# Fp8 weights of the last feed-forward measured in the first one, rounded in the second cross-attention and parked in DRAM, with the first self-attention reordered

**Profile.** The page is one execution under the profiler, slowest core; times in us unless marked ns, Lnnn a source line. Parts: engine busy times, 40 slices in busy tenths (PEclk is TensorE's granted clock), DMA queues, the critical chain, the costliest instruction groups (busy, mean ns, idle before and its releaser), DMA issues. The chain is left out here.

```text
span 2644.0 us, 40521 instructions
## 1 busy us (share of the span) xinstructions
PE 2175.0 (82%) x15645; PEld 1845.0 (70%) x15664; DVE 1568.0 (59%) x3050; ACT 1223.2 (46%) x3183; POOL 762.8 (29%) x820
## 2 busy tenths in 40 slices
PE   5999998378888885599978799999999999525876
PEld 5888888367777765477767688889989888412443
DVE  3455555546566654777756555554554555586677
ACT  3455544256666653443433244444444444253366
POOL 2222222566566651144430111111111122100011
PEclk8899999689999987699989799999999999856999
DMA  3000000200000001500010032122231121210000
GB/s 128 1 1 1 1 1 1 72 5 5 5 5 5 5 1 67 197 1 1 1 44 1 32 124 84 74 111 73 73 112 63 58 73 49 76 52 0 1 32 32
DMA packets 35974, 110.37 MB, mean 42 GB/s; under 512 B 3132, under 2 KB 10301, under 8 KB 30664
## 3 DMA queue, kind: packets, MB, share of 16 engines
q1 hardware_dynamic: 35784, 107.78, 11.3%
HBM read 90.98 MB, written 16.78 MB: 41 GB/s over the span
## 5 line engine op out<-in xcount | busy, mean ns | idle before, releaser
L1877 POOL TENSOR_TENSOR x_probs<-x_probs,x_total 128x512 f32<-128x512 f32 x128 | 133.2, 1040 | 586.5 <-DVE x_total L1847 586.3
L1819 ACT ACTIVATE x_probs<-banks,x_nmax 128x256 f32<-128x256 f32 x256 | 119.0, 469 | 212.3 <-DVE x_nmax L1836 212.3
L133 ACT ACTIVATE x_probsT_hi<-banks 128x512 fp32r<-128x512 f32 x256 | 143.6, 606 | 127.5 <-PE banks L1761 120.7
L139 DVE TENSOR_TENSOR x_probsT_lo<-banks,x_probsT_hi 128x512 fp32r<-128x512 f32 x256 | 165.1, 675 | 47.2 <-ACT x_probsT_hi L133 46.9
L517 PE MATMUL banks<-x_turned,x_wq_hi 128*128 128x256 f32 x1024 | 185.8, 282 | 8.2 <-DVE x_turned L139 8.2
L517 PE MATMUL banks<-x_probsT_hi,x_V_hi 128*128 128x256 f32 x512 | 158.6, 310 | 39.7 <-DVE x_probsT_lo L139 39.1
L923 ACT ACTIVATE x_probs<-banks,x_nmax 128x240 f32<-128x240 f32 x256 | 114.3, 459 | 140.3 <-DVE x_nmax L953 140.2
L815 POOL TENSOR_TENSOR x_probs<-x_probs,x_total 128x960 f32<-128x960 f32 (+1 forms) x128 | 130.4, 1040 | 161.0 <-DVE x_total L965 161.0
L502 POOL TENSOR_TENSOR a_probs<-a_probs,a_total 128x512 f32<-128x512 f32 x64 | 93.9, 1467 | 246.0 <-DVE a_total L472 246.0
L517 PEld LDWEIGHTS banks<-x_turned,x_wq_hi 128*128 128x128 f32 x1024 | 157.1, 190 | 9.4 <-DVE x_turned L139 9.4
L446 ACT ACTIVATE a_probs<-banks,a_nmax 128x128 f32<-128x128 f32 (+1 forms) x256 | 104.1, 419 | 126.5 <-DVE a_nmax L462 126.5
(11 more groups left out here) (450 smaller groups left out, 7272.9 us busy)
## 6 DMA issues: line engine op xcount, KB each, us to landing
x_turned<-x_parked SPq DMA_DIRECT2D x24, 1536.0 KB, 6.7
x_parked<-x_turned SPq DMA_DIRECT2D x8, 1536.0 KB, 5.8
x_raw_q<-in_L_xattn_Wq_dram SPq DMA_DIRECT2D x5, 1024.0 KB, 5.3
x_raw_o<-in_L_xattn_Wo_dram SPq DMA_DIRECT2D x5, 1024.0 KB, 7.9
x_all<-in_x_dram SPq DMA_DIRECT2D x2, 2048.0 KB, 18.6
x_ys<-in_ctx_dram SPq DMA_DIRECT2D x16, 256.0 KB, 4.0
f_raw<-in_L_ffn_W_g_dram SPq DMA_DIRECT2D x4, 1024.0 KB, 7.0
f_raw<-in_L_ffn_W_u_dram SPq DMA_DIRECT2D x4, 1024.0 KB, 5.3
```

What stands on the lines that cost most here:

```text
L133: return eng.activation(out, in_, ACT.Copy, scale=scale)
L139: return eng.tensor_tensor(out, in_, high.bitcast(F32), ALU.subtract)
L1819: ins = eng.activation(probs[t][r][:, j, :], g.S[:, 2 * t + r, j * S:(j + 1) * S], ACT.Exp, bias=nmax[:, t, r, j:j + 1], accum_out=total[: ...
L1877: eng.tensor_tensor(probs[t][r][:, :, :], probs[t][r][:, :, :], total[:, t, r, :].unsqueeze(2).to_broadcast([P, 2, S]), ALU.mult).then_inc ...
```

**Timings so far.**

| | us |
|---|---|
| median of three runs | 2647.12 |
| lowest, highest | 2640.09, 2652.48 |
| the profiled execution | 2645.75 |
| its span | 2644.0 |
| busy in the span: PE, DVE, ACT, POOL | 2175.0, 1568.0, 1223.2, 762.8 |

**Reference program.**

```python
x = _layernorm(x + _L0_attn_ref(x, wq, wk, wv, wo))          # causal, 16 heads of 32
x = _layernorm(x + _L0_xattn_ref(x, ctx_1024, ...))          # normalised q, k; plus 16 extra keys
x = _layernorm(x + _L0_ffn_ref(x, W_g, W_u, W_d))            # signs of the weights, x as rounded integers
x = _layernorm(x + _L1_attn_ref(x, Wq, ...))                 # one key/value head
x = _layernorm(x + _L1_xattn_ref(x, ctx_1024, mask, Wq, Wk, Wv, Wo))   # 16 heads of 128
x = _layernorm(x + _L1_ffn_ref(x, w_fc, w_proj))

def _fp8_matmul(x2d, w):             # used twice in _L1_ffn_ref, with square(relu(h)) between
    scale_x = maximum(max(abs(x2d)) / 448, 1e-06)
    scale_w = maximum(max(abs(w)) / 448, 1e-06)
    x8, w8 = (x2d / scale_x).astype(float8_e4m3fn), (w / scale_w).astype(float8_e4m3fn)
    return matmul(x8, w8.T) * (scale_x * scale_w)
```

**Modification.** The two weights of the last feed-forward are no longer prepared in its block. A new class, `Fp8Weights` (made once as `w8`), carries them through three earlier sublayers:

- `ternary_ffn_0`: SP loads 16 chunks of 128 x 1024 (`wload`), VectorE takes each one's largest absolute value (`wmax`), two in a slot.
- `self_attention_1`: at the end of slot 1 these are reduced to one number for each weight (`wtop`), in slot 2 the scales are worked out (`wscale`).
- `cross_attention_1`: 16 slots, c = 8 to 23, take a chunk each. SP loads it again one slot ahead (`qload`), ScalarE scales it (`qscale`, two halves of two operations, the second through Abs into bf16), VectorE rounds it (`qround`, two halves of two operations), TensorE turns it in the next slot as bf16 in front of `q` (`qturn`), VectorE copies it out of PSUM and SP stores it (`qstore`) in DRAM, in `f1_parked`. `load` is moved from the head of a slot to behind `park` (and so behind `fetch`) and goes two batches ahead. In the last turn VectorE takes the largest absolute value of x for each batch (`xmax`, behind the normalisation; the last two are in the stage's tail).
- `fp8_ffn_1`: the first block is gone. The weights come ready from DRAM in three transfers (1, 1 and 2 MB). x is scaled, rounded and turned in eight chunks of 128 x 1024, two in front of the hidden pass and six inside it. Layouts of `fcT` and `projT` differ, so that a moving operand of the second product is four pieces of 128.
- The rounding has two operations in place of three: the mask of the exponent is gone, since the raised value is bf16.
- `self_attention_0`: in slot 5 `xt` stands right behind the scores, and in odd slots `av` stands in front of `pt`.

The diff, cut to its core:

```diff
     fill = {0: [(("k", 1), 0)], 2: [(("q", 1), 0)], 4: [(("v", 1), 0), (("out", 0), -1)],
-            5: [(("xt", 0), 1), (("xt", 1), 1), (("out", 1), -1), (("fin", 0), -1)],
+            5: [(("out", 1), -1), (("fin", 0), -1)],
             6: [(("fin", 1), -1), (("k", 0), 1)], 7: [(("q", 0), 1)]}
...
         steps.append(((s, "score", *divmod(s, QT)), 0))
+        if s == 5:
+            steps += [((s, "xt", t), 1) for t in range(QT)]
         steps.append(((s, "max", *divmod(s, QT)), 0))
         steps.append(((s, "exp", *divmod(s, QT)), 0))
         steps.append(((s, "scale", *divmod(before[0], QT)), before[1]))
         if s == 2:
             steps.append(((s, "xload"), 1))
         steps += [((s, *job), shift) for job, shift in fill.get(s, ())]
-        steps += [((s, "pt", *part), earlier[1]) for part in parts_of(earlier[0])]
         if s % 2:
             steps.append(((s, "av", ((s - 5) % SLOT) // 2), -1 if s < 5 else 0))
+        steps += [((s, "pt", *part), earlier[1]) for part in parts_of(earlier[0])]
         if s == 3:
             steps.append(((s, "v", 0), 0))
...
+class Fp8Weights:
+    X, FC, PROJ = range(3)
+    CHUNKS, WIDTH = 16, 2 * D
...
+        self.parked = nc.dram_tensor("f1_parked", [P, self.CHUNKS, self.WIDTH], BF16, kind="Internal").ap()
...
+    def scales(self, eng, columns, steps):
+        scale, inverse = self.scale[:, columns], self.inverse[:, columns]
+        eng.tensor_scalar(scale, self.scaled[:, columns], 1.0 / FP8_MAX, 1e-6, ALU.mult, ALU.max).then_inc(self.linked, 1)
+        eng.wait_ge(self.linked, steps + 1)
+        eng.reciprocal(inverse, scale).then_inc(self.linked, 1)
+        eng.wait_ge(self.linked, steps + 2)
+        eng.tensor_scalar(self.raise_by[:, columns], inverse, BELOW * 2.0 ** UP, None, ALU.mult).then_inc(self.linked, 1)
+def round_e4m3(eng, linked, n, raised, value, out):
+    eng.scalar_tensor_tensor(value, raised, LEAST, value, ALU.max, ALU.add).then_inc(linked, 1)
+    eng.wait_ge(linked, n + 1)
+    return eng.scalar_tensor_tensor(out, raised, LEAST, value, ALU.max, ALU.subtract, reverse1=True)
+            if m in (4, 8):
+                jobs.append(("wmax", 0, (m - 4) // 4))
+                if nxt:
+                    jobs.append(("wload", 1, (m - 4) // 4))
...
+                if kind == "wmax":
+                    half, = a
+                    eng.wait_ge(w8.loaded[half], 16 * (b.c + 1))
+                    top = 2 * b.c + half
+                    eng.tensor_reduce(w8.tops[:, top:top + 1], w8_raw[half][:, :], AX.X, ALU.max,
+                                      apply_absolute_value=True).then_inc(w8.topped, 1)
...
+              {1: [("wtop", 0)], 2: [("wscale", 0)]}.get(c, [])) for c in range(B)],
...
+        e = lambda kind, half: [(kind, 0, half)] if quant else []
         return (
-            n("load", 1) + ([("fetch", 0)] if fetch else []) + [("score", 0, 0, 0)] + p("max", -1, 1, 1) + f("yt", 1)
+            ([("fetch", 0)] if fetch else []) + [("score", 0, 0, 0)] + p("max", -1, 1, 1) + f("yt", 1)
             + p("exp", -1, 1, 1) + p("av", -1, 0)
-            + n("k", 1) + p("scale", -1, 1, 1) + f("xt", 1, 0) + f("xt", 1, 1) + f("park", 1)
-            + [("score", 0, 1, 0), ("max", 0, 0, 0), ("exp", 0, 0, 0)] + n("q", 1, 0) + [("scale", 0, 0, 0)]
-            + p("pt", -1, 2) + p("pt", -1, 3) + w("wk", 0)
-            + [("score", 0, 0, 1), ("max", 0, 1, 0), ("exp", 0, 1, 0)] + n("q", 1, 1) + [("scale", 0, 1, 0)]
+            + n("k", 1) + p("scale", -1, 1, 1) + f("xt", 1, 0) + f("xt", 1, 1) + f("park", 1) + ([("load", 2)] if more else [])
+            + [("score", 0, 1, 0), ("max", 0, 0, 0), ("exp", 0, 0, 0)] + ([("qturn", -1), ("qstore", -1)] if qlast else []) + n("q", 1, 0) + [("scale", 0, 0, 0)]
+            + p("pt", -1, 2) + p("pt", -1, 3) + w("wk", 0) + e("qscale", 0)
+            + [("score", 0, 0, 1), ("max", 0, 1, 0), ("exp", 0, 1, 0)] + e("qround", 0) + ([("xmax", -2)] if last > 1 else []) + n("q", 1, 1) + [("scale", 0, 1, 0)]
             + p("av", -1, 1) + n("v", 1) + w("wq", 0)
             + [("score", 0, 1, 1), ("max", 0, 0, 1), ("exp", 0, 0, 1)] + p("out", -1, 0) + [("pt", 0, 0)]
-            + [("scale", 0, 0, 1)] + p("out", -1, 1) + [("pt", 0, 1)] + w("wq", 1) + w("wv", 0) + p("fin", -1, 0) + p("fin", -1, 1)
+            + e("qscale", 1) + ([("qload", 1)] if qnext else []) + [("scale", 0, 0, 1)] + p("out", -1, 1) + [("pt", 0, 1)] + e("qround", 1) + w("wq", 1) + w("wv", 0) + p("fin", -1, 0) + p("fin", -1, 1)
             + ([("wo", 0, 0), ("wo", 0, 1)] if first else []))
-    ring = ("xt", "yt", "q", "k", "v", "pt", "av", "out")
+    ring = ("xt", "yt", "q", "k", "v", "pt", "av", "out", "qturn")
...
+    for c in range(NPASS * B):
+        turn, at = divmod(c, B)
+        slots.append(slot(c > 0, c < NPASS * B - 1, turn == 0 and at < B - 1, first=turn > 0 and at == 0, fetch=turn < final and at == 1,
+                          renew=turn < final and at == B - 2, quant=c in QUANT, qnext=c + 1 in QUANT, qlast=c - 1 in QUANT,
+                          more=c < NPASS * B - 2, last=at if turn == final else 0))
...
+            if kind == "qturn":
+                eng.wait_ge(q_done, plan.done("qround", b, "qround", 1))
+                for i in range(w8.WIDTH // P):
+                    ins = eng.transpose(bank.bitcast(BF16)[:, i * P:(i + 1) * P], q_rounded[:, i * P:(i + 1) * P], g.ident16[:, :])
+                ins.then_inc(full, 1)
...
+            if kind == "qscale":
+                half, = a
+                column, part = w8.column(b.c - QUANT[0]), slice(half * HALF, (half + 1) * HALF)
+                eng.wait_ge(q_loaded, plan.done("qloaded", b, "qload"))
+                if (count := plan.done("qround", b.plus(-1), "qround", half)) is not None:
+                    eng.wait_ge(q_done, count)
+                eng.activation(q_value[half][:, :], q_raw[:, part], ACT.Copy, scale=w8.inverse[:, column])
+                eng.activation(q_raised[half][:, :], q_raw[:, part], ACT.Abs, scale=w8.raise_by[:, column]).then_inc(q_valued, 1)
...
+            if kind == "qround":
+                half, = a
+                eng.wait_ge(q_valued, plan.done("qval", b, "qscale", half))
+                if (count := plan.done("full", b.plus(-1), "qturn")) is not None:
+                    eng.wait_ge(full, count)
+                round_e4m3(eng, q_linked, plan.start("qlink", b, 1, "qround", half), q_raised[half][:, :], q_value[half][:, :],
+                           q_rounded[:, half * HALF:(half + 1) * HALF]).then_inc(q_done, 1)
+            if kind == "qturn":
+                eng.wait_ge(full, plan.done("full", b, "qturn"))
+                if (count := plan.done("qstored", b.plus(-1), "qstore")) is not None:
+                    eng.wait_ge(w8.stored, count)
+                eng.tensor_copy(q_turned[:, :], g.R[:, plan.buf("R", b, "qturn"), :].bitcast(BF16)).then_inc(low, 1)
+            if kind == "xmax":
+                eng.wait_ge(linked, plan.done("link", b, "fin", 1))
+                n = b.c % B
+                eng.tensor_reduce(w8.x_tops[:, n:n + 1], g.x[:, b.columns(1, 0, QT * D)], AX.X, ALU.max,
+                                  apply_absolute_value=True).then_inc(w8.x_topped, 1)
...
+            if job[0] == "qload":
+                if (count := plan.done("qval", b.plus(-1), "qscale", 1)) is not None:
+                    eng.wait_ge(q_valued, count)
+                eng.dma_start(q_raw[:, :].rearrange("p (j d) -> p j d", d=D), w8.chunk(b.c - QUANT[0])).then_inc(q_loaded, 16)
+            if job[0] == "qstore":
+                eng.wait_ge(low, plan.done("low", b, "qturn"))
+                eng.dma_start(w8.parked[:, b.c - QUANT[0], :], q_turned[:, :]).then_inc(w8.stored, 16)
...
+                eng.wait_ge(w8.stored, 16 * w8.CHUNKS)
+                parked = w8.parked.rearrange("p n d -> p (n d)")
+                half = KD * P * HT // 2
+                for m in range(2):
+                    eng.dma_start(fcT[:, m * HT // 2:(m + 1) * HT // 2, :, :].rearrange("p m k n -> p (m k n)"),
+                                  parked[:, m * half:(m + 1) * half]).then_inc(fc_loaded[m], 16)
+                eng.dma_start(projT[:, :, :, :].rearrange("p c m n -> p (c m n)"), parked[:, 2 * half:4 * half]).then_inc(proj_loaded, 16)
...
+                def turn(c):
+                    if c >= 2:
+                        eng.wait_ge(copied, c - 1)
+                    eng.wait_ge(xrounded, c + 1)
+                    bank = g.R[:, 2 + c % 2, :].bitcast(BF16)
+                    for kt in range(KD):
+                        for t in range(QT):
+                            at = t * D + kt * P
+                            ins = eng.transpose(bank[:, kt * S + t * P:kt * S + (t + 1) * P], rounded[c % 2][:, at:at + P], g.ident16[:, :])
+                    ins.then_inc(turned, 1)
...
+                turn(0)
+                turn(1)
+                for n in range(NB):
+                    eng.wait_ge(copied, 2 * n + 2)
```

(37 more changed lines are left out.)

246 lines of the change are left out of this document (102 added, 144 removed).

**Outcome.** Run time went down by 4.2%.

The changed kernel took 2536.57 us (median of four runs, 2533.74 to 2538.91) against 2649.80 (2640.09 to 2653.91): a ratio of 0.9582, 95% interval 0.9562 to 0.9602. 2545 was forecast, range 2526 to 2590. The profiled spans are 2537.0 and 2644.0, so 107.0 less; 101.6 less was forecast. The sum came out well because two errors in it nearly cancel: the first self-attention gave 13.7 more than forecast, the block that goes 9.7 less. I cut both traces at the start of the last normalisation of each sublayer (before: 476.5, 1041.5, 1364.1, 1501.5, 2298.0; after: 445.1, 1011.6, 1336.4, 1472.1, 2280.0), and in the last sublayer at the end of the normalisation (which stands in no row itself, 0.55), at the first product and at the all-reduce behind the hidden pass.

The account below looks back on a forecast made before the run. TensorE was taken to bound most stages, except the last feed-forward's 119 us weight-preparing block. Terms -105.1 + 5 - 17.7 + 11.5 + 4 + 0.7 = -101.6 from 2645.75 gave 2544.1, plus 1.4 for the median: 2545 us, range 2526 to 2590.

Parts of the forecast that it names:

- The block that goes: Last feed-forward, normalisation end to first hidden product: 119.0 us become 13.9, a gain of 105.1, bounds 101 to 106.
- all-reduce and scales: Step before the hidden pass, from reduced columns of x to ScalarE's first scaling: 1.2 us, read off the old block.
- First self-attention: The reorder removes TensorE waits of 22.5 us behind late low halves, less 4.8 for a new wait: net -17.7.
- the +4.8 for a later maximum: First self-attention: the wait of 0.18 before slot 2's products grows by about 0.6, eight times.
- Rival B: The reorder of the first self-attention gives nothing: 2562 us; chance 0.14.
- Rival A: Second cross-attention: quantising work shows on VectorE, 16 x 4.1 = 66 in place of 4, 2607 us; chance 0.09.
- over 1 us behind the turned chunk: Sign of a wrong forecast: TensorE waits this long in quantising slots of the second cross-attention.
- slots of 23.3 in the last turn: Sign of a right forecast, second cross-attention: these beside slots of 23.7 in the second and third turns.
- Rival D: VectorE and GpSimd exclude each other in every round of the second cross-attention: 44 us more, 2589; chance 0.04.
- E: Second cross-attention: late turns idle TensorE and halve its clock, 9.35 us a slot, 2695 us in all; chance 0.03.
- Hidden pass: Last feed-forward: rounding six chunks of x makes VectorE the bound, plus turns: +5 us, bounds +2.9 and +9.
- rival C: First feed-forward: the abs-max work shows fully, 14 us more, 2559 us; chance 0.10.

Follow-up runs that it names:

- pe_tail: Changed kernel with TensorE and VectorE taking x's maximum over partitions in place of GpSimd's all-reduce, one tail abs-max moved forward: 2526.91 us, ratio 0.9567.
- loads_late: Changed kernel with the three transfers of ready weights issued only after GpSimd's all-reduce over x: 2531.75 us, ratio 0.9585.
- warm: Changed kernel with one more, unused all-reduce behind GpSimd's last instruction of the second cross-attention: 2528.45 us, one run.
- no_round: Changed kernel without scaling and rounding of the weights in the second cross-attention, ones used as weights: 2533.48 us, one run.
- pe_pool2: pe_tail with GpSimd doing only the subtraction in rounding chunks 2 to 7, VectorE the rest, one group earlier: 2525.56 us, ratio 0.9569.
- after_again: The changed kernel unaltered, profiled once more: 2537.89 us, ratio 0.9605.

**Why the prediction was right, point by point.**

The total is partly luck: the two terms with the largest errors, -13.7 and +9.7, lie on opposite sides.

- **The block that goes: right in kind, 9.7 short.** The failed step is "all-reduce and scales: old reduce end 2307.60 to ScalarE's start 2308.81, 1.2"; from the reduced columns to ScalarE's start it took 10.9. In the kernel before GpSimd had idled while VectorE reduced 128x8192 for 8.69, and was ready; I read the price of a step off a row in which its start-up was covered, and the change took that cover away. That the wait is GpSimd's, grows with the transfers and stands only behind other GpSimd work is shown by pe_tail, loads_late and warm; that the long reduce covered it is inferred, from the 5.50 of the second self-attention of which only 2.42 lie behind the input. The rule was to be had: the Trainium skill (GPSIMD Engine Reference, Instruction dispatch) puts the first call of a freshly loaded GpSimd kernel at some 6 us with no instruction to see. The 5.88 without traffic and the 5.75 in warm agree; 9.93 beside a running load is more than it says. That the wait is this fetch of code is its reading: the trace shows the idle time and what changes it, not its content, and no DMA packet is recorded from 1368 to 1381, around the wait in the second self-attention. The other steps of that stretch held: 2.74 to the reduced columns (2.83 forecast), 9.9 from ScalarE's start to the first product (9.8).
- **First self-attention: right, 13.7 too small.** The waits of 22.5 went (23.0). The step that failed is the +4.8 for a later maximum: with av alone a wait of that kind comes (0.66 a batch, before slot 7's scores and not where the 0.18 stood), and the earlier xt removes it, which I had not put together. And the 8.5 of clock behind the 3.89 wait had no term. Rival B is out.
- **Second cross-attention: right.** Turns 0.48 a slot (0.47 forecast), the four special slots 0.5 more each (1.0 forecast), rounding hidden elsewhere. The slots give 9.7; that the stage came to 11.4, so close to the 11.5, is chance, since its tail is 2.4 longer or not with the execution. Rival A is out by no_round. The sign "over 1 us behind the turned chunk" was met at the two turn starts (1.16): the bank was not free in time there, though I had argued that it would be. With the 0.63 and 0.64 at the renewals this goes with the 0.5 of the special slots. The sign of slots of 23.3 in the last turn was misread: they take 23.73 there in both kernels, and 23.28 is a slot before the first quantising one. Rival D did not come up, but was not tested: the rounds take 682 and 692 ns on average, as the same operation did alone, and none of the 64 ran beside a GpSimd instruction. E: the clock of a quantising slot is 1.00; round and turn were some 2.7 apart, though, not over 5.
- **Hidden pass: right in size (+6.3 for +5), in its mechanism in part.** I had VectorE as the bound. TensorE does wait for VectorE, but only for the rounded chunk, 0.35 at each of six turns. VectorE is busy 52.42 of 64.78, so it is not the bound of the whole pass. With less work on VectorE and an earlier start of the rounds, pe_pool2 takes 61.4, 2.8 over the 58.5 before, and 2.9 was forecast for the turns alone; so most of what came on top in the changed kernel was the late chunk.
- **First feed-forward: right (+2.2 for +4), rival C out.** The second self-attention came out 1.7 shorter and the first cross-attention 1.5 longer; after_again has +1.3 and +0.6 there, so neither is an effect of the change as far as is shown.

**What to carry to other kernels.**

Before you take a step's price from a row, ask what ran in front of it: an all-reduce that starts 0.2 behind its input may have spent the time of a long reduce getting ready, and making that reduce short moves its start-up onto the path. Price the removal of a wait of several microseconds on TensorE at the wait and the clock behind it. Work placed in another engine's gaps was free up to the slots whose gaps were already used. And profile the same kernel twice before you explain 2 us of one stage: here a tail of the same code took 64.8 or 67.2, at a granted clock of 0.92 or 0.85.

**What the runs showed of the hardware.**

An all-reduce over partitions that followed other work on GpSimd began after 5.50 (after, second self-attention) and 5.75 us (warm) of idle time with nothing shown as its cause. Counted from its input it began 5.88 behind it in loads_late, 9.93 behind it beside 4 MB of transfers, and 0.11 behind it where the last GpSimd instruction was another all-reduce. The next ordinary instruction came 7.44 behind the all-reduces in the second self-attention, 4.56 behind its own input. The tail of the second cross-attention took 64.8 at a granted clock of 0.92 and 67.2 at 0.85, in two executions of one kernel. A floor of 128x1024 bf16 took GpSimd 2.80 and VectorE 0.42.
